# Decoder stage of a layered kernel: projections of an item three steps ahead, values in two halves, memory rows and clears moved

## What was changed

Keys, queries and turned rows of an item are made one step earlier than before, all in one step, with a pair between them. Values are made in two halves at the start of a step. SP's stores stand last in a step. Memory rows are made two tiles a pair in step -1 into a bank of `ps_t` that is still unused, copied out by ACT, and turned into the table by POOL in step 12 (`TABLE_AT`); ahead of the first step POOL fills `k_st` first. The end of an item's work is spread: statistics at p = 0, root at p = 1, normalisation at p = 4, gain at p = 5, shift at p = 6. The normalisation of the input rows is spread over the steps -3 to -1 in another order, and the high halves of later weights go from p = 6 to p = 5.

```diff
-        TABLE_AT = 1
+        TABLE_AT = BATCHES + 4
-                for kind, n, at in ((QUERY, new, 1), (KEY, new, 4), (VALUE, nxt, 6), (TURN, turned, 7)):
+                for kind, n, at in ((VALUE, nxt, 0), (TURN, made, 2), (QUERY, made, 4), (KEY, made, 6)):   # made = t + 3
...
-        ps_rows = ps_near[:, :, :].rearrange("p t (n w) -> p (t n) w", w=2 * HD)
+        ps_rows = ps_t[1][:, 1, :].rearrange("p (n w) -> p n w", w=2 * HD)
... SP, in a step
                     if within(t):
                         load_m(t, 1)
-                    if within(new):
-                        store(new, q_hl, QUERY, q_dram, Q_ROWS, q_stored)
-                        store(new, k_hl, KEY, k_dram, K_ROWS, k_stored)
                     if within(nxt):
                         load_m(nxt, 0)
                     if within(new):
                         load_stacks(new, 0)
-                    if t in (-2, -1):
-                        for b in range(3):
-                            load_context(3 * t + 8 + b)
-                    if t == -1:
+                    if t == -2:
                         sp.dma_start(w_kv[:, :, :], wkv.rearrange("(c p) f -> p c f", p=P)).then_inc(w_kv_loaded, 16)
+                        for b in range(2, BATCHES):
+                            load_context(b)
+                    if within(made):
+                        store(made, q_hl, QUERY, q_dram, Q_ROWS, q_stored)
+                        store(made, k_hl, KEY, k_dram, K_ROWS, k_stored)
... PE
+                def memory_rows(b):
+                    if b == 0:
+                        pe.wait_ge(w_kv_loaded, 16)
+                    pe.wait_ge(ctx_loaded[b], 16)
+                    for k in range(b * TT, (b + 1) * TT):
+                        ...
+                    mm.then_inc(kv_filled, 1)
                 def pair_of_shifted(n, p):
+                    if n == 0 and p == 1:
+                        pe.wait_ge(kv_copied, 1)
-                pe.wait_ge(ones_set, ONES)          # now in pair_of_scores, for item 0, pair 0
...
+                        if p in (0, 1) and within(nxt):
+                            project_values(nxt, range(p, p + 1))
+                        if p == 2 and within(made):
+                            turn_rows(made)
+                        if p == 4 and within(made):
+                            project(QUERY, made, 0)
+                        if p == 6 and within(made):
+                            project(KEY, made, 1)
+                        if t == -1:
+                            memory_rows(p)
... DVE
-                        if p == 0 and within(new):
-                            rows_low(new)
+                        if p == 3 and within(made):
+                            rows_low(made)
...                     # queries' low at p = 5, keys' low at p = 7
+                        if p == 0 and within(older):
+                            statistics(older)
                         if p == 4 and within(older):
-                            statistics(older)
-                        if p == 6 and within(older):
                             normalise(older)
+                        if t == -2 and p == 7:
+                            row_norm(5)
+                            row_norm(6)
+                            row_stats(7)
... POOL
+                for k in range(2):
+                    nc.gpsimd.memset(k_st[k][:, :, :], 1.0).then_inc(ones_set, 1)
+                x_root(0)
...
+                        if p == 4 and t == TABLE_AT:
+                            finish_table()          # the DVE function's operations, from kv_raw, on POOL
-                        if p == 5 and within(older):
+                        if p == 1 and within(older):
                             root(older)
-                        if p == 7 and within(older):
+                        if p == 5 and within(older):
                             gain(older)
+                        if p == 6 and within(older):
                             shift(older)
                         if p == 6 and within(t):
                             add_bias(t)
                         if p == 7:
                             ...                     # low_part, add_residual(old), as before
```

More of the change, by code:

```diff
@@ L381, in source, with project @@
                     return h_hl[n % 2][:, :, :, :] if causal(n) or k == 0 else ctx_hl[:, :, :, b * SEQ:(b + 1) * SEQ]
[L383 to L388, removed]
+                def project(kind, n, k):
+                    weights_ready(n, k)
+                    if k == 1 and not causal(n):
+                        pe.wait_ge(ctx_split, n - BATCHES + 1)
+                    pe.wait_ge(near_emptied, near[kind, n])
                     wt, frm = layers[n // BATCHES].weights[k][1], source(n, k)
-                    for fc in halves:
+                    for fc in range(DC):
                         for dc in range(DC):
@@ L394, in project, with project_values @@
                                                       start=(dc == 0 and m == r), stop=(dc == DC - 1 and m == LO))
[L395 to L400, removed]
+                    mm.then_inc(near_filled, 1)
+                def project_values(n, tiles):
+                    if tiles[0] == 0:
+                        weights_ready(n, 2)
+                        pe.wait_ge(near_emptied, near[VALUE, n])
                     wt, frm = layers[n // BATCHES].weights[2][1], source(n, 2)
-                    for k in range(TT):
+                    for k in tiles:
                         for dc in range(DC):
@@ L406, in project_values @@
                                                       start=(dc == 0 and m == r), stop=(dc == DC - 1 and r == LO))
[L407 to L414, removed]
+                    if tiles[-1] == TT - 1:
+                        mm.then_inc(near_filled, 1)
+                def memory_rows(b):
[3 more added lines that the diff above has]
+                    for k in range(b * TT, (b + 1) * TT):
                         for dc in range(DC):
@@ L452, in pair_of_scores @@
                 def pair_of_scores(n, p):
+                    if n == 0 and p == 0:
+                        pe.wait_ge(ones_set, ONES)
                     for j in range(2):
@@ L574, in copy_values, with copy_rows @@
                                          scale=1 / LIFT).then_inc(near_emptied, 1)
+                HIGH_AT = 5
+                def copy_rows():
+                    act.wait_ge(kv_filled, BATCHES)
+                    nc.scalar.copy(kv_raw[:, :, :], ps_rows[:, :, :]).then_inc(kv_copied, 1)
                 for n in range(FIRST):
@@ L676, in normalise @@
                     ins.then_inc(normed, 1)
[L678 to L696, removed]
                 row_stats(0)
@@ L708, in _ @@
                             maximum(nxt, 2 * p + 1)
-                        if p == 0 and within(new):
-                            rows_low(new)
[L711 to L714, removed]
+                        if p == 3 and within(made):
+                            rows_low(made)
+                        if p == 5 and within(made):
+                            projected_low(made, QUERY, q_hl)
@@ L729, in _ @@
[L729 to L739, removed]
+                        if t == -3 and p == 3:
+                            row_norm(1)
+                            first_low(2)
@@ new lines, in _ @@
+                        if t == -3 and p == 5:
+                            row_norm(2)
+                            row_stats(3)
+                            row_stats(4)
+                        if t == -2 and p == 1:
+                            row_norm(3)
+                            row_norm(4)
+                        if t == -2 and p == 3:
+                            row_stats(5)
+                            row_stats(6)
+                        if t == -2 and p == 7:
+                            row_norm(5)
+                            row_norm(6)
+                            row_stats(7)
@@ L741, in _ @@
+                        if t == -1 and p == 4:
+                            row_norm(7)
             @block.gpsimd
@@ L793, in shift, with finish_table @@
                                             be[n // BATCHES][:, :].unsqueeze(1).to_broadcast([P, TT, D]), ALU.add).then_inc(shifted, 1)
-                for b in range(2):
-                    x_root(b)
+                def finish_table():
+                    pool.wait_ge(cleared, 1)
+                    pool.wait_ge(kv_copied, 1)
+                    nc.gpsimd.memset(kv_rows[:, :, VALUE_AT + HD], 1.0)
+                    for at in STACKS_AT:
+                        ins = nc.gpsimd.memset(halves[:, :, at + STACK], 1.0)
+                    ins.then_inc(table_done, 1)
+                    for at in STACKS_AT:
+                        for part in range(2):
+                            ins = nc.gpsimd.tensor_copy(halves[:, :, at + part * HD:at + (part + 1) * HD], kv_raw[:, :, 0:HD])
+                    ins.then_inc(table_done, 1)
```

(12 more changed lines are left out.)

61 lines of the change are left out of this document (21 added, 40 removed).

## The computation

```python
def _mha(q_in, k_in, v_in, Wq, Wk, Wv, bv, causal):     # 16 heads of 16 features
    q, k = einsum(q_in, Wq), einsum(k_in, Wk)
    v = einsum(v_in, Wv) + bv
    scores = einsum('bhse,bhte->bhst', q, k) * 16 ** -0.5
    if causal: scores = where(tril, scores, -inf)
    return softmax(scores) @ v

x = input_tensor                                         # already layer-normalised
x = _layernorm(_mha(x, x, x, ..., causal=True) + x, g1, be1)
x = _layernorm(x + _mha(x, encoder_output, encoder_output, ..., causal=False), g2, be2)
...                                                      # feed-forward, third layernorm
# third block: mkv = ctx_1024 rows times Wkv gives 32 features a row
```

## Baseline

| | us |
|---|---|
| median of three runs | 1415.44 |
| the profiled execution's own time | 1417.55 |
| its span, first to last instruction | 1415.8 |
| steps -1 to 14 of the decoder | 34.20 to 350.40 |
| its tail, until the feed-forward's first product | 350.40 to 384.38 |
| PE, DVE, ACT, POOL busy over the span | 77%, 67%, 43%, 30% |

### One profiled run, no edit

How to read it: one execution, slowest core, us unless ns; L and a number is a source line. 1 busy time by engine, 2 the same in 40 slices (tenths; PEclk the granted TensorE clock), 3 DMA queues, 4 the chain that set the end, 5 groups by cost and what they waited for, 6 DMA issues and landing times. The chain is left out here.

```text
span 1415.8 us, 26094 instructions
## 1 busy us (share of the span) xinstructions
PE 1086.1 (77%) x9362; PEld 734.0 (52%) x9362; DVE 944.0 (67%) x2608; ACT 610.6 (43%) x1227; POOL 431.5 (30%) x595
## 2 busy tenths in 40 slices
PE   2788888888399820388999999991577874999998
PEld 1465544444178720277778777881234432554554
DVE  4748777776247640478888888871677752677676
ACT  2346666666255300455666666641266661000000
POOL 4235764333426637012211121116543100010010
PEclk9978889998699955699999999995599996999999
DMA  6423335231123232656666666515332211000000
GB/s 182 125 83 106 99 95 158 80 91 46 34 78 119 103 108 100 231 206 231 243 218 208 236 241 222 199 44 170 103 90 75 80 38 61 31 30 23 31 8 16
DMA packets 127397, 164.26 MB, mean 116 GB/s; under 512 B 13075, under 2 KB 106022, under 8 KB 124326
## 3 DMA queue, kind: packets, MB, share of 16 engines
q1 hardware_dynamic: 123686, 153.41, 33.2%
q0 software_dynamic: 3584, 9.18, 2.0%
HBM read 117.01 MB, written 45.35 MB: 115 GB/s over the span
## 5 line engine op out<-in xcount | busy, mean ns | idle before, releaser
L1880 PE MATMUL moe_ps_u<-moe_x_hl,moe_up_hl 128*128 128x256 f16 x1932 | 227.5, 277 | 41.4 <-DVE moe_up_hl L1956 33.2
L1880 PEld LDWEIGHTS moe_ps_u<-moe_x_hl,moe_up_hl 128*128 128x128 f16 x1932 | 185.3, 99 | 83.6 <-DVE moe_up_hl L1956 39.7
L2129 PE MATMUL mix_ps_e<-wr_hl,mix_u_hl 128*128 128x512 f16 x768 | 173.4, 382 | 0.0
L2006 POOL CAST moe_mid_hl<-moe_mid 128x256 f16<-128x256 f32 x161 | 68.5, 425 | 315.5 <-DVE moe_mid L1971 315.5
L547 ACT ACTIVATE dec_probs<-dec_ps_t 128x768 f32<-128x768 f32 (+1 forms) x128 | 117.2, 916 | 77.5 <-PE dec_ps_t L449 76.5
L1956 DVE SCALAR_TENSOR_TENSOR moe_up_hl<-moe_up_in,moe_up_hl 128x512 f16<-128x512 f32 x161 | 105.2, 687 | 55.9 <-ACT moe_up_hl L1929 55.9
L2241 DVE SCALAR_TENSOR_TENSOR mix_acc<-mix_ps_e,mix_shares,mix_acc 128x256 f32<-128x256 f32 x256 | 110.4, 478 | 39.7 <-PE mix_ps_e L2129 39.3
L1929 ACT ACTIVATE moe_up_hl<-moe_up_in 128x512 f16<-128x512 f32 x161 | 99.1, 619 | 63.5 <-DMA moe_up_in<-in_moe_w 63.5
L2129 PEld LDWEIGHTS mix_ps_e<-wr_hl,mix_u_hl 128*128 128x128 f16 x768 | 75.1, 98 | 84.1 <-issue 2.4
L645 DVE CUSTOM_DVE_ANT_0 dec_dropped<-dec_ps_s,mask_row 128x128 bf16<-128x128 f32 (+1 forms) x256 | 76.1, 353 | 49.8 <-PE dec_ps_s L436 49.3
L1892 PE MATMUL moe_ps_y<-moe_down_hl,moe_mid_hl 128*128 128x256 f16 x966 | 109.0, 273 | 0.0
(11 more groups left out here) (275 smaller groups left out, 1965.6 us busy)
## 6 DMA issues: line engine op xcount, KB each, us to landing
moe_up_in<-in_moe_w SPq DMA_DIRECT2D x23, 1792.0 KB, 7.5
moe_down_in<-in_moe_w SPq DMA_DIRECT2D x23, 896.0 KB, 4.6
dec_q_dram<-dec_q_hl SPq DMA_DIRECT2D x48, 128.0 KB, 1.9
dec_k_dram<-dec_k_hl SPq DMA_DIRECT2D x48, 128.0 KB, 1.9
dec_q_st<-dec_q_dram SPq DMA_DIRECT2D x64, 96.0 KB, 2.6
dec_k_st<-dec_k_dram SPq DMA_DIRECT2D x64, 96.0 KB, 2.7
xs<-zeros SPq DMA_DIRECT2D x8, 736.0 KB
moe_x_in<-xs SPq DMA_DIRECT2D x23, 256.0 KB, 4.3
```

Of the source, the lines that this page charges most:

```text
L1880: mm = nc.tensor.matmul(bank[:, m, :], up_hl[t.slot][:, w, m, dc, f * P:(f + 1) * P], x_hl[t.slot][:, x, dc, :], start=(dc == 0 and w == x ...
L2129: mm = nc.tensor.matmul(ps_e[fill % RING][:, :, :], u_hl[t.slot][:, r, dc, k * P:(k + 1) * P], wr_hl[:, m, dc, 2 * q:2 * q + 2, :], start= ...
```

## On the chip

Change in run time: -2.4%.

The changed kernel takes 1381.84 us, median of 4 runs (1376.64 to 1384.06), against 1415.48 us before (4 runs); the ratio is 0.976, 95% interval 0.9726 to 0.9794. It is faster by 33.6 us; the forecast was 1377 us. The profiled execution took 1381.46 us with a span of 1379.7 us.

What follows compares the result with a forecast made beforehand. Bound by pairs of heads, mostly PE's, plus a stack wait and half clock at step ends. Terms 0, -17.8, -18.5 and -2 gave -38.3: 1379.2 us, 1377 us for the median; range 1359 to 1400.

Steps and rivals of the forecast that it cites:

- steps 0 and 1: From 55.43 to 105.49 us: 50.1 us become 16.5 + 15.8 = 32.3, a gain of 17.8 us.
- steps 2 to 14: From 105.49 to 350.40 us: 244.9 us become 226.4, a gain of 18.5 us.
- Boundary wait and half clock: At step ends, PE's 2.25 us wait for stacks goes, and in most steps the 0.96 us of half clock.
- POOL's hold on DVE: In steps 3 to 8, DVE's statistics at p = 0 wait 2 us for POOL's residual; step 2 about 1 us.
- Norm at p = 4: Normalisation moved beside only a POOL select: counted at nothing, bounds -0.8 and +0.3 us a causal step.
- Table on POOL: Step 12, between root and gain, where POOL idles: up to 5 us once, counted at nothing.
- Context store: Store at the end of step 8 delays step 9's maxima and second half of the stacks: 2 us (0 to 5).
- Start: Everything up to 55.43 us: no change, bounds -4 and +4 us; first maxima near 34 to 35 us.
- rival C: Step -1: memory rows cost more than their cover, 12 us for 8 us of idle; +6 us, 1383 us; chance 0.09.
- A: Steps 2 to 8: POOL holds up nothing, so 13 us are saved too; 1364 us; chance 0.15.
- B: Step boundaries: the wait shrinks but stays, 1.2 us at 14 boundaries, half clock at 11; 1404 us; chance 0.13.
- D: Steps 2 to 14, statistics at p = 0: DVE's hold grows to 5 us in all 13 steps; 1429 us; chance 0.05.

Runs made afterwards that it cites:

- e8: Changed kernel with the stores of queries and keys back ahead of the maxima and first half of the stacks in SP's queue: 1481.04 us, ratio 1.0467.
- e1: Changed kernel with statistics of a finished item at p = 1 in place of p = 0, root at p = 2 in place of p = 1: 1374.87 us.
- e3: Changed kernel with the context's 2 MB store in step 15 in place of step 8: 1372.73 us, ratio 0.9689.
- e5: Changed kernel with only the first 2 of 16 tiles of memory rows made, the rest of the table zero: 1375.87 us, ratio 0.9724.
- e9: Changed kernel with the edits of e1, e2 and e3, and memory rows of items 0 and 1 moved to step -2: 1361.32 us, ratio 0.9613.
- e10: As e9, with the load of the next 256 KB piece of weights issued last in SP's step in place of first: 1357.66 us, ratio 0.9587.
- e11: As e10, with the start's last two norms and one statistics at p = 5 of step -2 in place of p = 7: 1355.78 us, ratio 0.9577.
- e2: As e1, with POOL's bias at p = 2 in place of p = 6: 1367.46 us, ratio 0.9668.

## Afterwards

### Why the prediction was right, and where its terms were off

In spans: before 1415.8, after 1379.7 us, 36.1 less; 38.3 were forecast.

| part | forecast | measured |
|---|---|---|
| up to step 0 | 0 | +2.2 |
| steps 0 and 1 | -17.8 | -18.8 |
| steps 2 to 14 | -18.5 | -18.7 |
| tail | -2 | -1.9 |
| behind the feed-forward's start | 0 | +1.1 |

The agreement to 0.2 us in steps 2 to 14 is in part luck. Step 9 was forecast 3.65 us too short, steps 10 to 14 together 2.8 us too long, and steps 2 to 8 together 1.1 us too long.

- *Boundary wait and half clock:* right. A second-layer step takes 16.3 us (16.6 forecast) at 1.00. Its eight pairs are 2.32, 1.87, 1.87, 1.87, 2.18, 1.88, 2.44, 1.88: the pair of values and half a projection costs 2.32, where I took 2.4. e8 shows that SP's order carries it. The fit is as narrow as worked out: in step 10 the last issue of the next item's stacks is

```profile
247.02 0.93 SPq L317 DMA_DIRECT2D dec_k_st<-dec_k_dram  x2
```

  which with 2.6 us to land is 0.7 us ahead of the next step, at 251.24. Waits of 0.2 to 0.9 us are left at some boundaries, and of 0.4 to 1.6 us at pair 4 of some causal steps, where the second half of the stacks is first used; e1 to e3, e5, e9, e10 and e11 have one or more at pair 4.
- *POOL's hold on DVE:* right in place, and the size in part by luck. 2.0 us were worked out, 2.29 measured; the queue is 6.1 us against 6.3. Causal steps take 17.66 us against 17.8, steps 7 and 8 18.26 against 18.4. But I had named it as one wait that costs the step its full 2 us, on top of 15.8. In the runs DVE's hold costs the step 1.3 us at pair 1 (e1), the late select costs PE another 1.0 at pair 0 (e2), and the step without both is 17.66 - 1.3 - 1.0 = 15.3 us. A base 0.5 us too long covered a delay 0.3 us too short.
- *Norm at p = 4:* the rows of steps 4 and 10 show

```profile
134.45 1.24 DVE L682 TENSOR_SCALAR dec_total<-dec_total,dec_mv,dec_rstd 128x256 f32<-128x256 f32 x2
244.50 0.73 DVE L682 TENSOR_SCALAR dec_total<-dec_total,dec_mv,dec_rstd 128x256 f32<-128x256 f32 x2
```

  beside POOL and alone. It was 1.66 beside the bias. In step 4 POOL was not only at a select, as I had it: the low half of a context, written at p = 3 but begun only when ACT's half was done, runs until 134.90 us, and the select until 135.54. With a select alone beside them, in steps 6 and 7, the two norms took 1.09 and 0.95 us. The 0.36 and 0.22 us over 0.73 lie within what the Trainium skill's lock (SBUF — State Buffer, Who interferes with whom) allows for a select of 0.64. Pair 4 stayed at 2.13 us, PE's own. Nothing, as counted.
- *Table on POOL:* 271.20 to 274.5 us of step 12, between root and gain; the step took 16.30 us like its neighbours. Nothing, as counted.
- *Context store:* the mechanism right, the size not. I took 2 us with bounds to 5; step 9 lost 22.25 - 16.30 = 5.95. I had set the later start against a mean landing only and not counted the half clock behind the wait; e3 gives the 5.9 us back.
- *Start:* rival C in part. Memory rows took 12.5 us at a clock of 0.64 and at least 5.1 of them had no cover (e5), against up to 4. First scores came at 31.29 and first maxima at 34.9 us, as walked. The net +2.2 us lies within the bounds of -4 to +4; in e1 to e3 it is +0.2 to +1.2.
- Rivals A, B and D did not come: L672 waits in steps 2 to 8, and in no second-layer step before the tail; L433 waits for the stacks at one boundary, 0.84 us.

Open is why the part behind the feed-forward's start varies from one kernel's profile to another (1025.2 us in e2, 1035.8 in e10) though its instructions are the same. That is as much as the differences between e9, e10 and e11, so their order is not shown.

### What to carry to other kernels

When a step is moved a step earlier, look first at what the DMA queue's written order makes of it: the same lead with the stores left in place cost 66 us instead of giving 34. Then walk the slack of each handover between engines: statistics at the head of a step behind a residual at its end had none, and a 6 us queue on POOL, busy about 30% of the whole kernel but 73% of these steps, set two waits a step. Moved work costs what sticks out in its new place, and what it holds up there: of the 12 us of memory rows 5 or more stuck out in step -1, and in the tail they gained nothing, for the table made from them stood ahead of the last item's statistics on DVE.

### What the runs showed of the hardware

The 32-column float32 products of the memory rows took 1.75 us for 8 instructions at half clock (0.22 each) and 0.98 to 1.08 us at full (0.12 to 0.135). One 2 MB store that takes 7.8 us to land, issued just ahead of 96 KB loads on the same queue, made PE wait 3.8 us for them, and the lower clock behind it took the loss to 6 us. From 205 to 225 us the loads' median time to landing was 4.5 and 5.1 us, against 2.6 over the whole profile, and SP took 1.64 and 2.61 us to issue two of them, against some 0.9.
